# A four-layer gated attention and expert stack: low-rank merges in pairs on different TensorE rows, POOL's long preparations on DVE and ACT, other order tables

**Trace summary.** One profiled execution on the slowest core, in us unless ns is written; L12 is line 12 of the kernel. 1 busy time (PEld: TensorE's weight loads), 2 busy tenths in 40 slices (PEclk: granted clock), 3 DMA queues, 4 the chain that ended last, 5 costly groups with the idle time before them and its releaser, 6 DMA issues.

```text
span 274.9 us, 5364 instructions; the slowest of 8 cores (268.7 to 274.9 us)
## 1 busy us (share of the span) xinstructions
PE 228.9 (83%) x1978; PEld 170.9 (62%) x1978; DVE 181.7 (66%) x610; ACT 135.6 (49%) x287; POOL 91.0 (33%) x127
## 2 busy tenths in 40 slices
PE   2857896999999999979925679789988867997996
PEld 1645575999998677756615455478976534452544
DVE  5757946297666968787586778776856357457423
ACT  2348931665645528653313679452212016559971
POOL 4823776999913159303031100000001020013330
PEclk9999997799999959995555799999999557589999
DMA  7629930289710020000000000000000000000000
GB/s 172 204 72 306 303 143 1 53 191 263 303 45 0 1 79 0 2 0 5 0 0 0 0 2 1 2 2 0 0 2 0 0 4 0 0 2 1 4 0 21
DMA packets 5738, 15.03 MB, mean 55 GB/s; under 512 B 672, under 2 KB 3360, under 8 KB 5152
## 3 DMA queue, kind: packets, MB, share of 16 engines
q1 hardware_dynamic: 5712, 14.69, 17.8%
HBM read 13.37 MB, written 0.13 MB: 49 GB/s over the span
## 4 chain that ended last, share of the span: by engine, by line
PE 62%; DVE 12%; ACT 11%; DMA 5%; issue 4%; SPq 3%; POOL 2%; DVEq 0%; POOLq 0%; ACTq 0%
PE ps L708 6%; PE ps L694 6%; PE ps L608 6%; PE ps L776 5%; DMA pack_l<-in_l 4%; PE ps L574 4%; PE ps L622 4%; PE ps L848 4%; PE ps L666 3%; ACT rl L981 3%; SPq L1563 3%; PE ps L763 3%; PE ps L835 3%; PE ps L545 2%; PE ps L550 2%
## 5 line engine op out<-in xcount | busy, mean ns | idle before, releaser
L427 POOL TENSOR_TENSOR rstd<-vare,minus_half 128x1 f32<-128x1 f32 x20 | 11.4, 570 | 129.9 <-DVE vare L1208 117.5
L981 ACT ACTIVATE rl<-ps,nm 128x256 f32<-128x256 f32 x96 | 38.8, 475 | 16.2 <-DVE nm L1242 12.9
L608 PE MATMUL ps<-pack_first,rl 128*128 128x128 f32 x192 | 31.6, 296 | 7.7 <-ACT rl L981 7.1
L608 PEld LDWEIGHTS ps<-pack_first,rl 128*128 128x128 f32 x192 | 22.0, 147 | 15.1 <-ACT rl L981 11.6
L1242 DVE CUSTOM_DVE_ANT_0 ps<-ps,pack_mask 128x256 f32<-128x256 f32 x64 | 25.4, 451 | 3.8 <-PE ps L595 3.7
L1088 ACT ACTIVATE pT<-ps,pack_ffn 128x512 f32<-128x512 f32 x32 | 21.0, 693 | 6.8 <-PE ps L835 6.6
L1257 DVE COPY pT<-ps 128x512 f32<-128x512 f32 x24 | 16.5, 687 | 8.0 <-PE ps L608 8.0
L708 PEld LDWEIGHTS ps<-xT,pack_l 128*128 128x128 f32 x144 | 20.6, 206 | 1.0
L1319 DVE SCALAR_TENSOR_TENSOR pT<-pT,rl 128x512 f32<-128x512 f32 x18 | 14.1, 800 | 10.1 <-ACT rl L1025 7.4
L595 PE MATMUL ps<-kS,qS 128*128 128x256 bf16 x96 | 18.0, 284 | 3.3 <-DMA kS<-kp 2.3
L708 PE MATMUL ps<-xT,pack_l 128*128 128x128 f32 x144 | 20.4, 288 | 0.0
(11 more groups left out here) (247 smaller groups left out, 467.4 us busy)
## 6 DMA issues: line engine op xcount, KB each, us to landing
pack_ffn<-in_ffn SPq DMA_DIRECT2D x1, 3140.0 KB, 17.6
pack_l<-in_l SPq DMA_DIRECT2D x3, 1024.0 KB, 10.7
pack_l<-in_l SPq DMA_DIRECT2D x3, 512.0 KB, 7.5
kS<-kp SPq DMA_DIRECT2D x36, 32.0 KB
pack_ffn<-in_ffn SPq DMA_DIRECT2D x1, 768.0 KB, 15.5
pack_att<-in_att SPq DMA_DIRECT2D x1, 641.0 KB, 14.8
pack_att<-in_att SPq DMA_DIRECT2D x1, 576.0 KB, 6.5
lora_home<-in_lora SPq DMA_DIRECT2D x3, 192.0 KB, 8.7
```

Source lines behind the costliest of these rows:

```text
L608: last = pe.transpose(bank(rot[n % 2], k * T, T), rl[h][:, n % 2, k * P:(k + 1) * P], W["ident"])
L981: ins = act.activation(rl[h][:, n % 2, k * S:(k + 1) * S], bank(rot[n % 2], k * S, S), ACT.Exp, bias=nm[h][:, g, j + k:j + k + 1], scale=- ...
```

**Starting point.**

| | before |
|---|---|
| time, median of 3 runs | 276.23 us (274.63 to 278.03) |
| time of the profiled execution | 276.79 us |
| its span on the slowest core | 274.9 us (cores 268.7 to 274.9) |
| mean granted TensorE clock of the slowest core | 0.870 |
| PE busy | 228.9 us, 83% |
| DVE busy | 181.7 us, 66% |
| ACT busy | 135.6 us, 49% |
| POOL busy | 91.0 us, 33% |
| chain that ended last | PE 62%, DVE 12%, ACT 11%, DMA 5%, issue 4%, POOL 2% |

**Computes.**

```python
# L1_ffn: ternary weights
def weight_quant(w):
    scale = 1.0 / jnp.clip(jnp.mean(jnp.abs(w)), 1e-05)
    return jnp.clip(jnp.round(w * scale), -1.0, 1.0) / scale
...
# L2_ffn: E = 8, DIM = 128, HID = 256, R = 16
def _lora_in(xf, W, b, A, B):
    base = jnp.einsum('td,ehd->teh', xf, W)
    low = jnp.einsum('ter,ehr->teh', jnp.einsum('td,erd->ter', xf, A), B)
    return base + low + b
...
h1 = _lora_in(xf, W1, b1, A1, B1)
h3 = _lora_in(xf, W3, b3, A3, B3)
g = jax.nn.silu(h1) * h3
y_e = _lora_out(g, W2, b2, A2, B2)
...
# L3_ffn: 16 experts on heads of 16
hmid = jax.nn.gelu(jnp.einsum('td,edi->tei', t, W1) + b1, approximate=False)
```

**Patch.** TensorE multiplies the low-rank factors two banks at a time. The factors of the three weights lie at partitions 0, 32 and 64 of one tile; each of six pairs in `MERGES` takes two different ones of them, and their matmuls are issued in turn. A pair starts when both additions of the pair before are done. The ternary weights are made by DVE instead of POOL. The split of the fourth block's first weights is made by ACT (three copies to bf16) and DVE (two multiply-adds, each in place of a multiply and an add of POOL), in a tile of its own, which is loaded right after the other weights where before it was loaded after the second attention had begun. The order tables of all engines are others; only those of POOL and SP are shown.

```diff
 
 ORDER = {
     "POOL": (
-        "p a b a p b p49 b p a p23 a2 p a p b3 p7 a3 p a b3 a b a b2 a b a3 b a b2 a4 b3 a2 b4 "
+        "p2 a b2 a p53 b a p12 a2 p2 a b a b a b a b2 a b a2 b3 a b a3 b2 a b a b a3 b a b a b4 "
     ),
...
     "SP": (
-        "p5 a b "
+        "p3 a b "
     ),
 }
...
-        w1_rest = sb("w1_rest", [P, E3 * I3])
...
-        W["l3_w1"] = late[:, 2 * HALVES * N3 * T:2 * HALVES * N3 * T + E3 * I3]
+        W["l3_w1"] = sb("pack_l3_w1", [P, E3 * I3])[:]
...
-                yield
-                pool.wait_ge(sem("wscale"), 1)
-
-                yield
-                pool.wait_ge(sem("colsum"), 1)
-                for n, (name, to) in enumerate((("l1_w1", w1q), ("l1_w2", w2q))):
-                    w = W[name]
-                    yield from step(pool.tensor_scalar(w, w, wscale[:, n:n + 1], -1.0, ALU.mult, ALU.max))
-                    yield from step(pool.tensor_scalar(w, w, 1.0, MAGIC, ALU.min, ALU.add))
-                    yield from step(pool.tensor_scalar(to, w, -MAGIC, None, ALU.add))
-                pool.engine_nop().then_inc(sem("bit_weights"), 1)
                 yield from ones(2)
...
-                yield
-                pool.wait_ge(*arrived("ffn3"))
-                yield
-                pool.wait_ge(*arrived("l3_w1"))
-                w = W["l3_w1"]
-                for k in range(2):
-                    yield from step(pool.tensor_copy(w1s, w))
-                    yield from step(pool.tensor_scalar(w1_rest[:], w1s, W["less"][:, k:k + 1], None, ALU.mult))
-                    yield from step(pool.tensor_tensor(w, w1_rest[:], w, ALU.add))
-                pool.tensor_copy(w1s, w).then_inc(sem("w1s"), 1)
 
...
-                for n in range(12):
-                    m, c = divmod(n, 4)
-                    to = bank(PREP[n % 2])
+
+                def product(m, c, k, to):
+
+                    if m < 2:
+                        up, down = (("l2_a1", "l2_b1"), ("l2_a3", "l2_b3"))[m]
+                        return pe.matmul(to[:, k * H2:(k + 1) * H2], W[up][:, 2 * c + k, :], W[down][:, 2 * c + k, :],
+                                         start=True, stop=True)
+                    e, hc = divmod(4 * c + k, NH2)
+                    return pe.matmul(to[:, k * P:(k + 1) * P], W["l2_a2"][:, e, hc * P:(hc + 1) * P], W["l2_b2"][:, e, :],
+                                     start=True, stop=True)
+
+                for n, ((m, c), (m_, c_)) in enumerate(MERGES):
                     if n == 0:
                         for name in ("l3_keys", "l0_out_bias", "wscale", "row_bias"):
                             yield
                             pe.wait_ge(sem(name), 1)
-                    elif n >= 2:
-                        yield
-                        pe.wait_ge(sem("merged"), n - 1)
-                    if m < 2:
-                        up, down = (("l2_a1", "l2_b1"), ("l2_a3", "l2_b3"))[m]
-                        for k in range(2):
-                            last = pe.matmul(to[:, k * H2:(k + 1) * H2], W[up][:, 2 * c + k, :],
-                                             W[down][:, 2 * c + k, :], start=True, stop=True)
                     else:
-                        for k in range(4):
-                            e, hc = divmod(4 * c + k, NH2)
-                            last = pe.matmul(to[:, k * P:(k + 1) * P], W["l2_a2"][:, e, hc * P:(hc + 1) * P],
-                                             W["l2_b2"][:, e, :], start=True, stop=True)
-                    last.then_inc(sem("lora"), 1)
+                        yield
+                        pe.wait_ge(sem("merged"), 2 * n)
+                    for k in range(2):
+                        first = product(m, c, k, bank(PREP[0]))
+                        if m_ < 2:
+                            second = product(m_, c_, k, bank(PREP[1]))
+                        else:
+                            product(m_, c_, 2 * k, bank(PREP[1]))
+                            second = product(m_, c_, 2 * k + 1, bank(PREP[1]))
+                    first.then_inc(sem("lora"), 1)
+                    second.then_inc(sem("lora"), 1)
...
-                    pe.wait_ge(sem("bit_weights"), 1)
+                    pe.wait_ge(sem("bit_weights"), 2)
...
-                            pe.wait_ge(sem("w1s"), 1)
+                            pe.wait_ge(sem("w1s"), 3)
...
+                for k in range(3):
+                    yield
+                    if k:
+                        act.wait_ge(sem("w1_rest"), k)
+                    else:
+                        act.wait_ge(*arrived("l3_w1"))
+                        yield
+                        act.wait_ge(sem("l0_out_bias"), 1)
+                    act.activation(w1s, W["l3_w1"], ACT.Copy).then_inc(sem("w1s"), 1)
+
...
-                        dve.reciprocal(wscale[:], wmean[:]).then_inc(sem("wscale"), 1)
+                        yield from step(dve.reciprocal(wscale[:], wmean[:]))
+                        dve.engine_nop().then_inc(sem("wscale"), 1)
+
+                        yield
+                        dve.wait_ge(sem("colsum"), 1)
+                        for n, (name, to) in enumerate((("l1_w1", w1q), ("l1_w2", w2q))):
+                            w = W[name]
+                            yield from step(dve.tensor_scalar(w, w, wscale[:, n:n + 1], -1.0, ALU.mult, ALU.max))
+                            yield from step(dve.tensor_scalar(w, w, 1.0, MAGIC, ALU.min, ALU.add))
+                            dve.tensor_scalar(to, w, -MAGIC, None, ALU.add).then_inc(sem("bit_weights"), 1)
+
+                yield
+                dve.wait_ge(*arrived("ffn3"))
+                w = W["l3_w1"]
+                for k in range(2):
+                    yield
+                    dve.wait_ge(sem("w1s"), k + 1)
+                    dve.scalar_tensor_tensor(w, w1s, W["less"][:, k:k + 1], w, ALU.mult, ALU.add).then_inc(sem("w1_rest"), 1)
 
                 yield
                 dve.wait_ge(*arrived("ffn2"))
                 for n in range(12):
-                    m, c = divmod(n, 4)
+                    m, c = MERGES[n // 2][n % 2]
                     yield
                     dve.wait_ge(sem("lora"), n + 1)
                     w = W[("l2_w1", "l2_w3", "l2_w2")[m]][:]
...
+                sp.dma_start(W["l3_w1"], A["l3_w1"]).then_inc(sem("w_l3_w1"), 16)
                 yield from stack_keys(2)
 
-                for h in halves:
-                    yield
-                    sp.wait_ge(*of(h, "xn_ready", LN_OF_ATT[1] + 1))
-                sp.dma_start(W["l3_w1"], A["l3_w1"]).then_inc(sem("w_l3_w1"), 16)
...
+MERGES = (((0, 0), (1, 0)), ((0, 1), (2, 0)), ((1, 1), (2, 1)), ((0, 2), (1, 2)), ((0, 3), (2, 2)), ((1, 3), (2, 3)))
```

More of the change, by code:

```diff
@@ L538, in prepare @@
                             pe.wait_ge(sem(name), 1)
-                    elif n >= 2:
+                    else:
                         yield
-                        pe.wait_ge(sem("merged"), n - 1)
-                    if m < 2:
-                        up, down = (("l2_a1", "l2_b1"), ("l2_a3", "l2_b3"))[m]
-                        for k in range(2):
-                            last = pe.matmul(to[:, k * H2:(k + 1) * H2], W[up][:, 2 * c + k, :],
-                                             W[down][:, 2 * c + k, :], start=True, stop=True)
-                    else:
-                        for k in range(4):
-                            e, hc = divmod(4 * c + k, NH2)
-                            last = pe.matmul(to[:, k * P:(k + 1) * P], W["l2_a2"][:, e, hc * P:(hc + 1) * P],
-                                             W["l2_b2"][:, e, :], start=True, stop=True)
-                    last.then_inc(sem("lora"), 1)
+                        pe.wait_ge(sem("merged"), 2 * n)
[8 more added lines that the diff above has]
+                    second.then_inc(sem("lora"), 1)
             def half(h):
```

**Predicted.** The prediction took TensorE's program order to bound the kernel where the change acts. Its sum was 276.2 - 4.5 (pairs) + 1 (DVE's moved work) = 272.7 us, 8 times in 10 between 267 and 278.

**Effect.** Run time went up by 3.4%.

| | before | after |
|---|---|---|
| time, median of 4 runs each | 276.27 us (274.63 to 278.03) | 285.13 us (283.63 to 287.49) |
| ratio after to before, 95% interval | | 1.034 [1.023, 1.046] |
| time of the profiled execution | 276.79 us | 284.28 us |
| its span on the slowest core | 274.9 us | 282.5 us (cores 279.2 to 282.5) |
| mean granted TensorE clock of that core | 0.870 | 0.866 |

What follows compares the result with a forecast made beforehand.

Steps and rivals of the forecast that it cites:

- TensorE's program order bounds the kernel: From 84 to 160 us the chain of waits runs through TensorE's low-rank products, 12.1 of 76 us, without POOL.
- The pairs give back 4.5 us: Low-rank products issued in turn on different rows overlap; at best 12.1 us halve, giving back 6, taken as 4.5.
- other waits: From 120 us TensorE is busy only 15.2 of 20 us; waits absorb part of the 6 us, leaving 4.5.
- Taking the preparations from POOL gains nothing by itself: POOL's long preparations are off the chain from 84 to 160 us, so moving them gains nothing by itself.
- DVE's 7 us of moved work cost 1 us: Eight moved operations, priced at 0.68 us per 128x512, make about 7 us on DVE, mostly hidden; 1 us charged.
- The way to the other side: TensorE waits at five pairs for two 0.68 us additions, DVE's 7 us fall late: about 280 us; slower 0.12.

**Why the prediction was wrong.**

The prediction was 272.7 us, between 267 and 278; the kernel takes 285.1 us. Its steps, one by one:

**TensorE's program order bounds the kernel.** This described the kernel before well: the low-rank products were 12.1 of 76 us of its chain of waits. It was not followed to its end: what stands in such a chain depends on the order of instructions, and the change replaced that order on every engine. In the changed kernel TensorE works 6.9 us less and is idle for 14.5 us more (228.9 to 222.0 us busy, in a span of 274.9 and then 282.5 us).

**The pairs give back 4.5 us.** The mechanism was right and stronger than assumed: the products' busy time on TensorE fell from 15.95 to 7.95 us, and TensorE waited only 2.0 us for DVE's additions. The step that failed is to count it as time of the kernel, and the term of 4.5 us was too large. With the pairs alone the kernel took 277.9 us where the kernel before took 278.4, a ratio of 0.997 [0.987, 1.006]. The deduction for "other waits" was sized at 1.5 of 6 us; the run allows at most 1.3% (3.6 us), and its median shows half a microsecond. The rest became waiting: from the second half's layer norm ahead of the second attention to its norm ahead of the ternary feed-forward, the stage with the products, TensorE was idle for 3.8 to 4.9 us on cores 4 to 7 of the kernel before, and for 9.9 to 11.2 us on the same cores with the pairs alone.

**Taking the preparations from POOL gains nothing by itself.** Right: POOL's busy time fell by 25.6 us, and no run shows a gain from it.

**DVE's 7 us of moved work cost 1 us, because DVE is busy for 14.7 of 20 us and can hide it.** This step failed by its size: about 5 us in place of 1. With the moved preparations alone the kernel took 283.4 against 278.4 us, a ratio of 1.019 [1.012, 1.026]. A busy share says how much room an engine has, not whether the room is in front of the moved instruction. In that run TensorE was busy for only 7.1 of the 12 us from 56 us on, where before it was busy for all 12, because DVE had the ternary weights to make between two operations of the experts that TensorE waited for. The stretch that was looked at (100 to 140 us) was also the wrong one: the ternary weights are made at 54 to 63 us. And 0.68 us was the wrong price for all of it: one 128x512 operation took 3.06 to 3.08 us beside POOL's fills of 128x2048 and 128x1024, and 0.41 us on the second of the two weights, where no fill ran.

**The new order tables.** They had no term in the sum at all. This is the step that matters most, and the main cause of the measured outcome: with the change's code and the tables of before the kernel took 282.1 us, 1.4% [0.8, 2.0] over the kernel before; with its own tables it has 3.4% [2.3, 4.6], and 4.0% [3.3, 4.8] in a second measurement. So of about 9.5 to 11 us, the code costs 4 us and the tables about 5.5 to 7 us, with an uncertainty of about 3 us. With tables of before the moved work's place was bad (4.9 us of idle time at 56 to 68 us), and the new tables do mend that place (0.65 us of idle time in it); they lose more than that elsewhere.

Where they lose it shows when two traces of the same code are laid side by side, one with the tables of before and one with the new ones. It is not at the second attention, though TensorE is idle there for 3.4 of the 12 us from 88 us on, against 0.2 in the kernel before. With the change's code and the tables of before it is idle for 1.4 of these 12 us, and more just before and behind them; the second half's layer norm ahead of that attention comes at 99.9 us, where the change has 99.2 and the kernel before 93.4 (medians of the 8 cores of one execution). From the start up to the second half's norm ahead of the ternary feed-forward, TensorE is idle for 29.6 us with the old tables and for 28.5 us with the new ones, so up to there the idle time is the code's. From there to its norm ahead of the third attention the second half takes 16.2 or 16.3 us on every core under the old tables, in the kernel before and in three runs with changed code, and 21.2 to 21.8 us on every core of all six runs with the new tables from the second attention on, one of which has the code of before. TensorE's idle time in that stretch is 8.1 us with the old tables and 11.1 with the new, and in the third attention behind it 4.8 and 7.0 us (medians of 8 cores, same code). Those 5.2 us are more than the whole difference of 4.6 us in idle time (56.1 and 60.7 us).

One piece of the longer stretch is read from the trace: at 157 us the second half's layer norm waits 2.7 us on DVE behind a copy of the other half that TensorE has not fed yet. No run has this one wait taken away, so what it is worth, and what the rest of the 5 us is made of, stays open. With the first block's part of the tables as before, the ratio was 1.035 [1.025, 1.045] against 1.040, and that stretch took 21.4 us all the same, so the first block is not shown to be a cause. A version with the later part alone as before was not run.

Two costs that the trace suggests are not shown to be a cause. Under the new tables the ternary weights could be put back on POOL (288.7 us, where the change measured beside it took 289.7), and POOL's fills could be moved away from DVE's operation (which fell from 3.06 to 0.42 us, and the kernel took 289.0 us). Neither moved the time by as much as it varies, which is some 3 us.

**The way to the other side.** It was put at about 280 us, for waits of the pairs for two additions and for DVE's late 7 us. The first half of it was wrong (2.0 us of waits in all, and no loss with the pairs alone). The second half was right in kind: DVE's moved work cost about 5 us by itself, and with tables of before the code ends at 282.1 us. But the 285.1 us of the change come in the larger part from the tables, which it did not name. Its chance of 0.12 left no room for the new order of every engine.

**What to carry to other kernels.**

Where in-order queues weave two independent streams, the order is part of the work: a new order needs a term of its own in the sum, and the question to put to it is which stream each wait now holds up that it has nothing to do with. Work moved to an engine with room is hidden only if the room lies ahead of the instruction that others wait for; look at the stretch in which it will run, not at a mean. And time taken off the bounding engine counts only where that engine is not waiting just behind it. To find where an order costs time, compare traces of the same code: the idle time that stood out between before and after ahead of 139 us was as long with the old order, and the loss to the order lay behind it.

**What the runs showed of the hardware.**

- Two products 16 rows deep on different TensorE rows overlap: 64 of them took 15.95 us of TensorE in turn, and 7.95 us in pairs; in the chain they alternate at 0.11 us each at a granted clock of 0.94, and at 0.21 us at 0.50 (1.2 GHz). The Trainium skill, "TensorE: Matmul & The Clock Gate", section "Part 3: Packing small matmuls — row/col tiling", says that small matmuls on different row groups run at the same time; the trace agrees.
- DVE's `tensor_scalar` of 128x512, issued beside a row of fills on POOL, waited for several that followed each other, not for one: it lasted 3.06 us, from 54.82 to 57.88 us, past the ends of two fills of 128x2048 (3.54 us together, to 56.72) and of one of 128x1024 (to 57.61), and ended while small ones ran (57.66 to 57.98). With the fills moved away it took 0.42 us. A `scalar_tensor_tensor` of the same size right before it, beside the same fills, took its usual 0.69 us.
- The same changed kernel took 285.1 us on one occasion and 289.7 us on another, where the kernel before beside it took 276.3 and 277.6 us. The ratios, 1.034 and 1.040, have intervals that overlap, so it isn't shown that its loss varies. Single stretches repeat far better than whole times: one of 21.4 us took between 21.2 and 21.8 us on each of 48 cores of six traces.
